# A transformer block with a routed mixture of experts: the front laid out anew in five routing groups

## What was changed

The four routing groups of two batches become five: batches 0 and 1 alone, then three pairs. In the front, transposes of a batch go two batches ahead of its items, its logits and ScalarE's and VectorE's normalization are interleaved with the items, and the copy of the normalized rows for the second push is a DMA issued by SyncE and not a ScalarE copy. The low part of batches 0 and 1 moves to GpSimd. There are 80 warm-up matmuls and 8 more, not 48. The routing scratch moves from `shared_act` to expert weight buffers, so the shared expert no longer waits for the assignment, which now runs within it. Attention of batches 0, 1 and 2 stands before the expert loop, of batches 3, 4 and 5 within it. The bias additions and the softmax ratio move into the expert loop. The core of the diff:

```diff
-GROUPS = 4
-GT = TILES // GROUPS
-GB = GT // TPB
+
+GROUPS = ((0, 1), (1, 1), (2, 2), (4, 2), (6, 2))
+LAST = len(GROUPS) - 1
+GT = 2 * TPB
 EG = E * GT
 ITEMS = 3 * BATCH
-WARM = 48
+WARM = 80
...
+FRONT = 3
+DIAG_AT = {3: 3, 10: 4, 17: 5}
 LEFT_AT = {j + 1: b for j, b in DIAG_AT.items()}
 REST_AT = {j + 2: b for j, b in DIAG_AT.items()}
 ATTEND_AT = {j + 3: b for j, b in DIAG_AT.items()}
 STATS_AT = {j + 4: b for j, b in DIAG_AT.items()}
 SETS = ((0, 1, 2), (3, 4, 5), (6, 7))
-MOMENTS_AT = {13: 0, 34: 1}
-SHIFT_AT = {16: 0, 37: 1}
+MOMENTS_AT = {2: 0, 23: 1}
+SHIFT_AT = {5: 0, 26: 1}
 
 SUMMED = (24, 26) + tuple(30 + 2 * n for n in range(BATCH - 2))
-NORMAL_AT = {17: 0, 18: 1, 19: 2, 38: 3, 39: 4, 40: 5}
-ADD_AT = {18: 0, 19: 1, 20: 2, 39: 3, 40: 4, 41: 5}
-RATIO_AT = 5
+NORMAL_AT = {7: 0, 11: 1, 14: 2, 28: 3, 30: 4, 32: 5}
+ADD_AT = {8: 0, 12: 1, 15: 2, 29: 3, 31: 4, 33: 5}
+BIAS_AT = {9: 0, 16: 1, 18: 2, 19: 3, 20: 4, 22: 5, 24: 6, 25: 7}
+RATIO_AT = 34
...
-        marks, cum = sb("marks", [P, GROUPS, E, GT + 1], fp16), sb("cum", [P, GROUPS, E, GT + 1], fp16)
+        marks, cum = ([sb(f"{n}{g}", [P, E, k * TPB + 1], fp16) for g, (b, k) in enumerate(GROUPS)] for n in ("marks", "cum"))
...
+        lg, pos = (e1_sb[0][:, n * EG:(n + 1) * EG] for n in range(2))
+        picked = e1_sb[0][:, 2 * EG:4 * EG]
...
             load_x(0)
             sp.dma_start(cst1[:, :], first_consts).then_inc(first_in, 16)
             load_x(1)
             sp.dma_start(w1_sb[:, :, :], w1.rearrange("n p d -> p n d")).then_inc(w1_in, 16)
+            load_x(2)
             sp.dma_start(cst2[:, :], route_consts).then_inc(route_in, 16)
-            load_x(2)
             sp.dma_start(bcol[:, :], bias_cols).then_inc(cols_in, 16)
             sp.dma_start(w2_sb[:, :, :], w2.rearrange("n p d -> p n d")).then_inc(w2_in, 16)
             load_x(3)
             sp.dma_start(brow[:, :], bias_rows).then_inc(rows_in, 16)
-            sp.dma_start(cst3[:, :], last_consts).then_inc(last_in, 16)
+            load_x(4)
+
+            def copy_rows(g):
+
+                sp.wait_ge(a_xn, ready(g))
+                sp.wait_ge(a_xn_act, ready(g))
+                sp.dma_start(wide[1][:, tiles_of(g), 0:D], xn[:, tiles_of(g), :]).then_inc(a_two[g], 16)
+
+            copy_rows(0)
+            copy_rows(1)
...
+            copy_rows(2)
+            sp.dma_start(cst3[:, :], last_consts).then_inc(last_in, 16)
+            copy_rows(3)
             sp.dma_start(slot_x[E * REGION:E * REGION + EMPTY_TILES * SLOTS, :], pads[E * SLOTS:PADS, :]).then_inc(padded, 16)
+            copy_rows(4)
...
+            def a_low(b):
+                pool.wait_ge(a_hi, b + 1)
+                at = slice(b * SEQ, (b + 1) * SEQ)
+                nc.gpsimd.tensor_tensor(xT_lo[:, at], xnT[b], xT_hi[:, at].bitcast(fp32), ALU.subtract).then_inc(a_low_pool, 1)
...
             a_root(0)
             a_root(1)
+            a_low(0)
             a_root(2)
+            a_low(1)
             pool.wait_ge(numbered, TOP)
-            push(0, 0, 0)
+            push(0, 0)
             a_root(3)
-            push(0, 0, 1)
-            push(0, 1, 0)
-            push(0, 1, 1)
-            for g in range(1, GROUPS):
-                for k in range(TOP):
-                    for part in range(GB):
-                        push(g, k, part)
+            push(0, 1)
+            push(1, 0)
+            a_root(4)
+            push(1, 1)
+            for g in range(2, len(GROUPS)):
+                push(g, 0)
+                push(g, 1)
...
-            def a_copy(b):
-                act.wait_ge(a_xn, b + 1)
-                act.wait_ge(a_xn_act, b + 1)
-                nc.scalar.activation(batch(wide[1], b)[:, :, 0:D], batch(xn, b), ACT.Copy).then_inc(a_two, 1)
...
             a_normal(0)
+            a_out(0)
+            a_normal(1)
+            a_out(1)
             act.wait_ge(cols_in, 16)
             nc.scalar.mul(qbias[:, :], bcol[:, B_2:B_2 + 1], INV_SCALE).then_inc(q_bias, 1)
-            a_out(0)
-            a_out(1)
-            a_normal(1)
             act.wait_ge(q_bias, 1)
             gelu(0)
             for m in range(ITEMS):
+                b, n = m // 3, m % 3
                 if m + 1 < ITEMS:
                     gelu(m + 1)
-                if m % 3 < 2:
+                if m == 0:
+                    a_normal(2)
+                if n < 2:
                     evac(m)
-                if m == 0:
-                    a_copy(0)
-                    a_copy(1)
-                elif m == 2:
-                    a_out(2)
-                    a_out(3)
-                elif m == 4:
-                    a_normal(2)
-                    a_copy(2)
-                    a_copy(3)
-                elif m == 6:
-                    a_out(4)
-                    a_out(5)
-                elif m == 7:
-                    a_normal(3)
-                elif m == 8:
-                    a_copy(4)
-                    a_copy(5)
-                elif m == 9:
-                    a_out(6)
-                    a_out(7)
-                elif m == 11:
-                    a_copy(6)
-                    a_copy(7)
-                elif m == 13:
+                if n == 1 and b + 2 < BATCH:
+                    a_out(b + 2)
+                if n == 2 and b + 3 < BATCH:
+                    a_normal(b + 3)
+                if m == ITEMS - 7:
...
-                    scores_left(0, 1)
-                if b == BATCH - 1:
-                    scores_rest(0, 0)
-            attention_out(0, 1)
+                    scores_left(0, 7)
+            scores_rest(0, 6)
+            scores_left(1, 5)
+            attention_out(0, 7)
+            scores_rest(1, 4)
+            scores_left(2, 7)
+            attention_out(1, 5)
+            scores_rest(2, 6)
+            attention_out(2, 7)
...
             a_stats(0)
             a_stats(1)
+            a_shifts(0)
             a_normal(0)
-            a_normal(1)
             dve.wait_ge(w1_high, 1)
             nc.vector.tensor_tensor(w1_lo[:, :, :], w1_sb[:, :, :], w1_hi[:, :, :].bitcast(fp32), ALU.subtract).then_inc(w1_low, 1)
+            a_shifts(1)
+            a_normal(1)
+            a_stats(2)
             dve.wait_ge(route_in, 16)
             nc.vector.tensor_copy(before16[:, :], cst2[:, C_BEFORE:C_BEFORE + P]).then_inc(cast, 1)
-            a_low(0)
-            a_low(1)
-            a_stats(2)
             choose(0)
+            a_shifts(2)
             place(0)
-            dve.wait_ge(rows_in, 16)
-            nc.vector.tensor_tensor(lnb_bs2[:, :], brow[:, R_LNB:R_LNB + D], brow[:, R_BS2:R_BS2 + D], ALU.add).then_inc(ln_bias, 1)
-            values(0)
             a_normal(2)
             a_stats(3)
             a_low(2)
+            dve.wait_ge(rows_in, 16)
+            values(0)
+            choose(1)
+            a_shifts(3)
+            a_normal(3)
+            place(1)
             a_low(3)
             values(1)
-            a_normal(3)
-            choose(1)
-            place(1)
+            a_stats(4)
+            choose(2)
             a_low(4)
+            values(2)
+            place(2)
+            a_shifts(4)
+            a_normal(4)
             a_low(5)
-            values(2)
+            values(3)
+            nc.vector.tensor_tensor(lnb_bs2[:, :], brow[:, R_LNB:R_LNB + D], brow[:, R_BS2:R_BS2 + D], ALU.add).then_inc(ln_bias, 1)
+            choose(3)
             a_low(6)
+            values(4)
+            place(3)
             a_low(7)
-            values(3)
-            choose(2)
-            place(2)
-            values(4)
-            choose(3)
-            place(3)
             values(5)
-            assign()
             dve.wait_ge(ws1_high, 1)
             nc.vector.tensor_tensor(ws1_lo[:, :], ws1_sb[:, :], ws1_hi[:, :].bitcast(fp32), ALU.subtract).then_inc(ws1_low, 1)
+            choose(4)
             values(6)
-            dve.wait_ge(ln_bias, 1)
+            place(4)
+            values(7)
             dve.wait_ge(a_xn_act, BATCH)
-            for b in range(4):
-                add_bias(b)
-            values(7)
-            for b in range(4, BATCH):
-                add_bias(b)
-            dve.wait_ge(r_start, 1)
             for b in range(BATCH):
-                for c in range(CS):
-                    shared_product(b, c)
+                shared_product(b, 0)
+                if b == 0:
+                    assign()
+                elif b == 1:
+                    assign_rows()
+                shared_product(b, 1)
                 if b:
                     add_shared(b - 1)
                 if b == BATCH - 2:
-                    scores_diag(0, 0)
+                    scores_diag(0, 6)
+            scores_diag(1, 4)
+            scores_diag(2, 6)
...
             weight_low(0)
+            attention_stats(0)
+            attention_stats(1)
+            attention_stats(2)
             rows_low(0)
-            attention_stats(0)
             for j in range(EXPERT_TILES):
...
+                if j in BIAS_AT:
```

(152 more changed lines are left out.)

144 lines of the change are left out of this document (74 added, 70 removed).

## The program it belongs to

```
xn = layernorm(x)                                # no weights, eps 1e-5
q, k, v = (gelu(xn @ W1n + b1n) @ W2n + b2n for n in "qkv")     # 128x128 each
s = (q @ k.T) / sqrt(128 * 256) * tril(ones)     # causal mask by product, no softmax
attn = layernorm(s @ v) * ln_w + ln_b
a, g = split(xn @ Ws1 + bs1)                     # shared expert, 256 wide
shared = (a * gelu(g)) @ Ws2 + bs2
logits = (xn @ Wr + br) / 1.5                    # 12 experts, the best 2, softmax over the two
act_e = geglu(xn @ We1[e] + be1[e])              # 384 wide
routed = sum over the two of w_e * (act_e @ We2[e] + be2[e])
out = x + attn + shared + routed
```

## Where the time went without the edit

| what | before |
|---|---|
| median of three runs | 343.85 us |
| the profiled execution: its own time, its span | 345.59 us, 343.8 us |
| TensorE (PE) busy, share of the span | 298.0 us, 87% |
| VectorE (DVE) busy | 234.3 us, 68% |
| ScalarE (ACT) busy | 195.4 us, 57% |
| GpSimd (POOL) busy | 172.9 us, 50% |
| granted TensorE clock, mean | 0.938 |
| attention's matmuls (L1001 and L1022), all eight batches | 20.6 and 19.1 us |
| pushes (L333), 64 of them | 62.7 us busy, 980 ns each |

### Its profile

The page is one execution under the profiler, slowest core; times in us unless marked ns, Lnnn a source line. Parts: engine busy times, 40 slices in busy tenths (PEclk is TensorE's granted clock), DMA queues, the critical chain, the costliest instruction groups (busy, mean ns, idle before and its releaser), DMA issues.

```text
span 343.8 us, 6832 instructions
## 1 busy us (share of the span) xinstructions
PE 298.0 (87%) x2193; PEld 273.5 (80%) x2193; DVE 234.3 (68%) x665; ACT 195.4 (57%) x408; POOL 172.9 (50%) x168
## 2 busy tenths in 40 slices
PE   4698798969998979989999998899999999999300
PEld 4666576748897879989999998899999999998300
DVE  4866646896543376658759857976677598793696
ACT  2654698553232255486556577656665566862590
POOL 3218777777775003535544862555465448556200
PEclk9578799999999989999999999999999999999955
DMA  7901111125791303656764774576496648601884
GB/s 224 389 1 33 55 56 57 49 84 146 214 344 49 95 2 113 219 174 203 241 215 139 245 241 162 169 259 222 129 299 220 219 149 277 210 31 50 291 308 134
DMA packets 36339, 57.71 MB, mean 168 GB/s; under 512 B 5264, under 2 KB 20240, under 8 KB 36080
## 3 DMA queue, kind: packets, MB, share of 16 engines
q1 hardware_dynamic: 31504, 47.31, 43.4%
q0 software_dynamic: 4800, 9.97, 8.0%
HBM read 45.20 MB, written 15.17 MB: 176 GB/s over the span
## 4 chain that ended last, share of the span: by engine, by line
PE 51%; DVE 9%; ACT 4%; issue 3%; DVEq 0%
PE bank L1069 14%; PE bank L876 8%; PE bank L877 8%; PE bank L878 8%; PE bank L1022 5%; PE bank L1001 4%; DVE x_all L850 2%; PE bank L1048 2%; DVE xT_lo L791 2%; ACT qT_all L480 2%; DVE wide L802 2%; PE bank L996 1%; DVE qT_all L726 1%; ACT xT_hi L498 1%; DVE xT_lo L796 1%
## 5 line engine op out<-in xcount | busy, mean ns | idle before, releaser
L339 POOL DMA_INDIRECT result<-h_sb,wide x86 | 94.4, 1098 | 106.5 <-DVE h_sb L810 91.2
L509 ACT ACTIVATE gate_sb<-bank,down 128x256 f32<-128x256 f32 x129 | 60.5, 472 | 51.6 <-PE bank L878 50.0
L876 PE MATMUL bank<-xT_hi 128*128 128x256 f32 x258 | 84.4, 327 | 6.0 <-DVE xT_lo L796 5.8
L1069 PE MATMUL bank<-down,wide 128*128 128x128 f32 x516 | 78.1, 274 | 0.0
L333 POOL DMA_INDIRECT slot_x<-wide,slot x64 | 62.7, 980 | 25.8 <-issue 18.2
L802 DVE SCALAR_TENSOR_TENSOR wide<-bank,down,gate_sb 128x256 f32<-128x256 f32 x129 | 61.2, 480 | 18.4 <-ACT gate_sb L509 17.0
L878 PE MATMUL bank<-xT_hi,xT_lo 128*128 128x256 f32 x258 | 73.4, 284 | 0.0
L877 PE MATMUL bank<-xT_lo,xT_hi 128*128 128x256 f32 x258 | 73.3, 284 | 0.0
L1069 PEld LDWEIGHTS bank<-down,wide 128*128 128x128 f32 x516 | 68.1, 191 | 0.0
L791 DVE TENSOR_TENSOR xT_lo<-up,xT_hi 128x768 fp32r<-128x768 f32 x43 | 41.1, 955 | 31.4 <-ACT xT_hi L498 31.4
L876 PEld LDWEIGHTS bank<-xT_hi 128*128 128x128 f32 x258 | 49.8, 193 | 7.7 <-DVE xT_lo L796 7.5
(11 more groups left out here) (120 smaller groups left out, 478.7 us busy)
## 6 DMA issues: line engine op xcount, KB each, us to landing
up<-in_expert SPq DMA_DIRECT2D x43, 384.0 KB, 3.2
down<-in_expert SPq DMA_DIRECT2D x43, 259.0 KB, 3.6
wide<-slot_x SPq DMA_DIRECT2D x43, 132.0 KB, 3.1
wide<-result SPq DMA_DIRECT2D x8, 512.0 KB, 7.7
x_all<-in_x SPq DMA_DIRECT2D x4, 512.0 KB, 5.7
out<-x_all SPq DMA_DIRECT2D x8, 256.0 KB, 2.3
slot_x<-in_pads SPq DMA_DIRECT2D x12, 132.0 KB
slot_x<-in_pads SPq DMA_DIRECT2D x1, 1452.0 KB
```

The source lines that it names most:

```text
L339: nc.gpsimd.indirect_dma_start(result, bass.IndirectOffsetOnAxis(ap=xs_sb[j % ROW_RING][:, s, D:D + 1].bitcast(u32), axis=0), ys_sb[:, j % ...
L509: nc.scalar.activation(egate[:, m % 4, :], bank[UP_BANKS[m % 4]][:, 0:SLOTS], ACT.Gelu, bias=e2_sb[j % WEIGHT_RING][:, CR + c:CR + c + 1]) ...
L876: mm(dst, w_high, x_high, start=True, stop=False)
L1069: last = mm(bank[u][:, s * D:(s + 1) * D], eact[:, u, c, s * P:(s + 1) * P], e2_sb[j % WEIGHT_RING][:, W_DOWN + c * D:W_DOWN + (c + 1) * D ...
```

## Expected

The prediction took TensorE to bound the kernel between its start and the tail. Front gain 11 us, less 2 for attention waits and 2.5 for the gap, made 6.5 us net: 337.3 us, range 331 to 343.5.

## On the chip

The edit saved 2.8% of the run time.

The changed kernel takes 335.43 us, the median of four runs (334.66 to 335.74), beside 344.7 us for the kernel before (343.26 to 346.59, its three runs and a fourth). The ratio is 0.9724 with a 95% interval of 0.9669 to 0.9780: it is faster, by about 9.5 us.

What follows compares the result with a forecast made beforehand.

Steps and rivals of the forecast that it cites:

- the front: TensorE's work before the shared expert: 13 + 53 = 66 us, so the shared part starts some 11 us sooner.
- pace of 2.2 us an item: Items in the front: VectorE's five routing chains and ScalarE keep up at about 2.2 us an item.
- some 3 us sooner: Start of the items: single-batch groups let them begin some 3 us sooner.
- The clock: TensorE's granted clock, 0.50 from 8 to 20 us, 0.75 from 30 to 40 us; longer warm-up should reach the first transposes.
- the two extra batches: Attention batches, about 5 us each, moved from the expert loop to its front; what they fill there they free later.
- the chain of waits between them: Three attention batches before the expert loop: their chain waits on ScalarE and VectorE for perhaps 2 us.
- The hand-over: Gap before the first expert product, 2.7 us: grows some 2.5 us by two further statistics and the third output's wait.
- the third output: Before the first expert product: waiting for it, with two further statistics of 0.86 us, adds some 2.5 us.
- The pushes: They start and end some 3 to 5 us sooner; rows are in before TensorE asks, so they do not bind.
- the tail: End of the kernel: untouched by the change.
- The way to slower: Interleaved in-order queues of VectorE, ScalarE and GpSimd block each other: no front gain, 4 us cost, 348 us; slower 0.09.

## Afterwards

### Why the prediction was right, and what it had wrong

The prediction was 337.3 us, 6.5 us faster, with a range from 331.0 to 343.5 us. The kernel took 335.43 us.

**The cause was the one named: the front.** TensorE had been idle or at a low clock between its start and the shared expert, and the new layout starts the shared expert at 63.74 us and not at 77.36 us. The shared expert and the expert loop then run the same matmuls. The prediction had 11 us for this; it was 13.6 us. This is the term that was mis-sized. Some of it was gained at once: the third item's product (v of batch 0) stood at 25.15 us before and stands at 19.41 us now. By batch 2 the lead is 14.0 us (the kernel before had by then done the transposes of one more batch and the logits of two more), as these rows of TensorE's timeline before and after show:

```profile
25.15 1.05 PE L935 MATMUL bank<-w_sb,h_sb 128*128 128x128 f32 x8
...
46.61 1.05 PE L935 MATMUL bank<-w_sb,h_sb 128*128 128x128 f32 x8
```

```profile
19.41 1.05 PE L989 MATMUL bank<-w_sb,h_sb 128*128 128x128 f32 x8
...
32.61 1.05 PE L989 MATMUL bank<-w_sb,h_sb 128*128 128x128 f32 x8
```

The prediction's pace of 2.2 us an item was right: from the third item to the ninth it was (32.61 - 19.41) / 6 = 2.20 us. What it had too late was the start. It let the items begin some 3 us sooner, at 13 us; the first hidden product stood at 16.47 us before and stands at 11.45 us now, 5.0 us sooner. The rest is the end, where the last items have no transposes or logits left and TensorE ran three of them in 62.83 - 58.84 = 3.99 us.

**Which part of the layout does it.** The prediction listed the longer warm-up, single-batch groups, transposes ahead and the copies taken off ScalarE, and put no share on any. The first group of one batch is the largest part that the runs single out. Its short choice lets the rank product, which stands early in TensorE's queue, run at 15.73 us after a wait of 1.03 us. With four groups of two batches in the new order the product for v of batch 0 came 5.2 us later than in the changed kernel; that run was then held up for another reason. A second one, with VectorE's statistics moved ahead of the first group's choice, waited 6.07 us for the rank product and started the shared expert 8.11 us later; it took 343.79 us, against 344.07 us for the kernel before on the same chip. About 3 us of the 8.11 us go with the moved statistics, so 5 us and not 8 us are shown for the small group, and for this order of the queues only. The copies as DMAs are the second part: alone in the old kernel they brought the start 3.7 us forward and the time down by 0.8% (0.46 to 1.13%), and put back on ScalarE in the new kernel they cost 1.5 us of the start. The warm-up is the smallest: the old 48 matmuls in the new kernel cost 1.3 us at the start of the shared expert. The parts do not add, and two were never taken alone: the transposes two batches ahead, and the assignment and the bias additions, which the change took out of VectorE's queue ahead of the last items. In the kernel before TensorE waited 1.69 and 1.02 us for VectorE just there, in the changed kernel not at all.

**The clock.** The prediction read the granted clock of 0.50 from 8 to 20 us and of 0.75 from 30 to 40 us as loss. In the sum that fits: of the 10.3 us by which the stretch of the items became shorter, 7.0 us are nearly the same matmuls at the higher clock. What it is as a cause is less clear. TensorE's level (1.2 or 2.4 GHz, 0.5 or 1.0 in the profile) came down after waits: in the kernel before it was 0.51 from 31.6 to 34.9 us, after a wait of 0.98 us, and 0.57 from 38 to 41.5 us, after one of 1.91 us. With 112 warm-up matmuls in the old kernel the ratio was 0.997 (0.9928 to 1.0013), but they ended 2.04 us before the first transposes and the clock was 0.50 again from 14 to 22 us. So no run shows the old order at full clock at the start, and whether it would have gained there stays open. In the new order the low clock of the first items, until about 15 us, cost the 1.3 us above.

**Attention in front.** The prediction had the two extra batches as neutral and the chain of waits between them as 2 us. There were no such waits: the part from the shared expert's start to the end of attention grew by 8.21 us, and one of these batches takes 105.44 - 101.01 = 4.43 us of TensorE's time in the trace, so two are 8.9 us. The 2 us were wrong, because shared-expert and attention products of other batches filled them. The loop gave back 7.16 us and not the 10 us that two times 5 us make. With batches 1 and 2 put back in the loop, and the statistics of attention behind the low part of the first rows as before, the loop was 8.86 us longer, the first expert product came 10.47 us sooner, and the kernel took 332.5 us, a ratio of 0.9638. With the statistics alone put back the ratio was 0.9639. So where attention stands made no difference that these runs can show: neutral, as the prediction said, and no share in the gain.

**The hand-over.** The prediction had 2.5 us more of gap before the first expert product, from two further statistics and the third output. It was 2.32 us, and with the statistics placed behind the low part of the rows the gap was 2.74 us again, as before the change, and the kernel took 333.55 us (ratio 0.9639 for 0.9724, with intervals that overlap a little). The size was right, the reason only in part. The statistics did it, but not two further ones of 0.86 us: before, the statistics of batch 0 stood behind the low part of the first rows, and the change put all three batches' ahead of it, 2.41 us in one row of VectorE. The wait for the third output had no share, since nothing is left of the growth once the statistics are moved.

**The pushes and the tail** were right in the main: the pushes ended 6.4 us sooner, somewhat more than the 3 to 5 us forecast, and the rows were in before TensorE asked for them; the tail changed by 0.35 us. The way to slower that the prediction named, the in-order queues holding each other up, is real but did not happen in the changed kernel. It happened in the first try with four groups, where a root behind 24 pushes held VectorE for 11.79 us and TensorE for 8.80 us, at 355.71 us in all.

In sum: 13.6 (11 forecast) for the front, -8.2 + 7.2 for the attention (-2 forecast), -2.3 (-2.5 forecast) for the gap, -0.35 for the tail, 9.9 us of span in the profiled executions. The two larger misses, of the front and of attention, both made the forecast too small, so it did not come right by errors that cancel.

### What to carry to other kernels

- Where several engines with in-order queues pass small pieces to each other, look first at the first piece: cutting the first group to the smallest unit was worth about 5 us here, because TensorE had one of its results early in its queue. Where such a result stands in the queue of the engine that needs it, and what stands ahead of it in the queue of the one that makes it (3 us here for statistics of a later group), counts as much. Place short operations that others wait for (a root of 1.7 us) ahead of long series (pushes of 1.26 us each).
- Do not read a low granted clock next to waits as time that warm-up gives back. Ask what the engine would have waited for at full clock, and look in the trace whether the warm-up reached the first real work: here 112 matmuls ended 2 us short of it.
- Moving work of a busy engine to another stage gained nothing here; what it put between the two stages (2.4 us of statistics on VectorE) cost 2.3 us.

### What the runs showed of the hardware that I had not expected

VectorE and GpSimd blocked each other. The low parts that moved to GpSimd read two tiles in SBUF. The timeline of the changed kernel, both engines:

```profile
10.24 1.27 POOL L355 TENSOR_TENSOR xT_lo<-s_all,xT_hi 128x512 fp32r<-128x512 f32 x1 [1.76 <-ACT xT_hi L423]
10.78 0.76 DVE L587 TENSOR_TENSOR mean<-stats 128x8 f32<-128x8 f32 x1
...
13.94 1.28 POOL L355 TENSOR_TENSOR xT_lo<-s_all,xT_hi 128x512 fp32r<-128x512 f32 x1
...
14.10 1.17 DVE L661 TENSOR_TENSOR marks<-choice 128x48 f16<-128x48 f16 x1
```

VectorE's sum for the mean of a group, with two operands in SBUF, usually takes 0.17 us and took 0.76 us; the sum of the marks took 1.17 us, where the same sum over twice the elements took 0.22 us in the kernel with four groups. Both ended within 0.05 us of GpSimd's subtraction (10.78 + 0.76 = 11.54 us and 10.24 + 1.27 = 11.51 us; 15.27 and 15.22 us). The Trainium skill, page "SBUF — State Buffer", section "Who interferes with whom", says that a VectorE instruction with two SBUF inputs contends with a GpSimd instruction that reads SBUF, and that the later of the two waits for the whole of the other. The trace agrees. In the second kernel with four groups two such VectorE instructions took 1.10 and 1.26 us instead of 0.17 us and ended at 13.30 and 17.04 us, GpSimd's subtractions at 13.27 and 17.01 us. In the changed kernel the second sum stands in the chain to the first rank product, for which TensorE waited 1.03 us; taking the low parts off GpSimd was not tried.

After gaps of the same 2.74 us before the first expert product TensorE's clock was not the same. In the kernel before, where two transposes break the gap into idle times of 0.73 and 1.61 us, the granted clock was 1.00 from 122.6 to 123.7 us and 0.50 from 124.5 to 126 us. With the statistics moved, where the transposes come at once and 2.53 us of idle time follow, it was 0.79 from 117.4 to 117.9 us and 0.50 from then to 121 us. After the gap of 5.06 us in the changed kernel it was 0.50 at once, and the first product took 0.58 us where it took 0.39 us in the other two.
